# Two attention stages with two heads per step, probabilities scaled before the product, and values as stationary operand

### Which function is being tuned?

```python
def _L1_attn_ref(x, Wq, bq, Wk, bk, Wv, bv, Wu, bu):        # second attention: 8 heads of 64
    scores = einsum('bihe,bjhe->bhij', q, k) / sqrt(e)
    scores = where(j >= i, -inf, scores)                    # strictly causal
    scores = where(i == 0, 0.0, scores)
    att = softmax(scores, axis=-1)
    att = where(i == 0, 0.0, att)                           # row 0 attends to nothing
    out = einsum('bhij,bjhe->bihe', att, v).reshape(b, t, h * e)
    return out @ Wu + bu

def _L2_ffn_ref(x, ...):                                    # routed block: 4 heads of 16, 2 key/value heads
    h = _rmsnorm(x, ln1_w)
    q, k, v = ...                                           # rotary turn of q and k
    scores = einsum('bhtd,bhsd->bhts', q, k) / sqrt(HD)     # causal
    y = einsum('bhts,bhsd->bhtd', softmax(scores), v)
    x = x + y @ wo.T
    ...                                                     # then a mixture of experts
```

### What does the change do?

Both stages now use Flow. A step is a Pair: two heads whose 64 channel rows lie in the lower and upper half of the partitions, so that each score product multiplies 64 rows and keys need no zeroed half (the routed block keeps two key planes with zeros for its two 32-row heads of a half). ScalarE sums each row of exponentials as it writes them, the vector engine inverts the sums, GpSimd multiplies the probabilities by them before the transposition, and the moves of transposed probabilities are divided between ScalarE and the vector engine. The value product has the values as its stationary operand and the probabilities moving; two heads of 64 channels (or four of 32 columns in the routed block) stand in column groups of the array. Its result is already channels by tokens, so the transposition of the output goes. Jobs of the next group (projections) and of this one (value products, output) have places among the steps.

```diff
 second_attention
-        kT = ctx.enter_context(nc.sbuf_tensor("a1_kT", [P, 2, 4, NTOK], F32))
-        prepare(K, [vt[:, :, :, C:C + 1]], [kT[C:P, 0, :, :], kT[0:C, 1, :, :]])
...
+        def kjob(u, c):
+            return ("act", lambda pe, b, g: pe.matmul(b[:, :], K.W("a1_k")[:, c * P:(c + 1) * P], x, start=True, stop=True),
+                    lambda a, b, g: a.activation(kT[u][:, c, :], b[:, :], ACT.Identity, bias=K.W("a1_kb")[:, c:c + 1]))
...
+        def pvjob(u, s, mp):
+            def mm(pe, b, g):
+                f = flow[0]
+                f.wait_turned(pe, g, 3 * s + 1 + mp)
+                f.wait_all_moved(pe, "val", g)
...
+                for a in range(2):
+                    m = 2 * mp + a
+                    for t, blk, kb, at in ((3 * s, m, 0, 0), (3 * s + 1 + mp, 2 * a, 0, P), (3 * s + 1 + mp, 2 * a + 1, 1, P)):
+                        for p in range(2):
+                            ins = pe.matmul(b[C * p:C * p + C, a * SEQ + at:a * SEQ + at + P], vt[u][:, 2 * s + kb, 2 * m + p, :],
+                                            f.pT[:, f.slot(u, t, f.RT), p, blk * P:(blk + 1) * P],
+                                            start=first[p], stop=True, skip_group_check=True)
...
+                return a.activation(oT[:, 2 * mp:2 * mp + 2, s * SEQ:(s + 1) * SEQ], b[:, :].rearrange("p (m q) -> p m q", m=2), ACT.Copy)
...
+        place = {("val", 0): (0, 0), ("val", 1): (0, 1), ("val", 2): (0, 2), ("val", 3): (1, 0), ("front", 0): (-5, 2),
+                 ("proj", 0): (-4, 0), ("proj", 1): (-4, 1), ("proj", 2): (-4, 2), ("proj", 3): (-3, 0), ("proj", 4): (-3, 2),
+                 ("proj", 5): (-2, 0), ("proj", 6): (-2, 2), ("proj", 7): (-1, 0),
+                 ("pv", 0): (4, 1), ("pv", 1): (5, 1), ("pv", 2): (7, 1), ("pv", 3): (8, 1), ("tail", 0): (9, 1)}
...
+                sets[u].append(Pair(early(0, s), early(1, s), [(0, 512, strict4)], [(0, M, P)]))
+                sets[u] += [Pair(late(0, s, mp), late(1, s, mp), [(SEQ * a + P, P, strict) for a in range(2)], [(0, 2, SEQ)]) for mp in range(2)]
+        flow[0] = Flow(K, ctx, front, sets, jobs, place, 2, turned=6, scaled=True, gone=[K.W("row0")[:, 0:1], None, None] * 2,
+                       marks={"stats": (0, -1), "norm": (0, 2)})
...
-    attention_stage(K, "a1", 2, front, make)
+    flow_stage(K, 2, front, make)
 second_routed_attention
...
+                for kb in range(2):
+                    for n in range(H):
+                        ins = pe.matmul(b[32 * n:32 * n + 32, kb * P:SEQ], vt[u][:, 2 * s + kb, n // 2, :],
+                                        f.pT[:, f.slot(u, 2 * s + n % 2, f.RT), n // 2, 2 * kb * P:SEQ + kb * P],
+                                        start=kb == 0, stop=True, skip_group_check=True)
...
+        place = {("pv", 0): (4, 2), ("front", 0): (-3, 2), ("proj", 0): (-2, 0), ("proj", 1): (-2, 1), ("pv", 1): (6, 1),
+                 ("proj", 2): (-2, 2), ("proj", 3): (-1, 0), ("proj", 4): (-1, 1), ("tail", 0): (7, 2)}
...
+                for n in range(2):
+                    sets[u].append(Pair(unit(0, n, s), unit(1, n + 2, s), [(0, P, causal), (SEQ, P, causal)], [(0, 1, P), (P, 1, SEQ)]))
+        flow[0] = Flow(K, ctx, front, sets, jobs, place, 2, turned=4, scaled=True,
+                       marks={"stats": (0, -1), "norm0": (0, 1), "norm1": (1, 0)})
...
-    piped_stage(K, 5, front, 5, make)
+    flow_stage(K, 5, front, make)
 lay_out
-    put("r2_o", [(0, 0, f("L2_ffn_wo").T)])
+    put("r2_o", [(32 * n, 0, f("L2_ffn_wo").T[16 * n:16 * n + 16]) for n in range(4)])
```

More of the change, by code:

```diff
@@ L1674, in make @@
     def make(ctx):
-        H = 8
-        qT = ctx.enter_context(nc.sbuf_tensor("a1_qT", [P, 4, NTOK], F32))
-        kT = ctx.enter_context(nc.sbuf_tensor("a1_kT", [P, 2, 4, NTOK], F32))
-        vt = values(ctx, nc, H, C)
-        osb = ctx.enter_context(nc.sbuf_tensor("a1_o_sb", [P, GT, H * C], F32))
-        prepare(K, [vt[:, :, :, C:C + 1]], [kT[C:P, 0, :, :], kT[0:C, 1, :, :]])
-        x = K.xU[:, :]
-        def qjob(c):
-            return ("vec", lambda pe, b, i: pe.matmul(b[:, :], K.W("a1_q")[:, c * P:(c + 1) * P], x, start=True, stop=True),
-                    lambda v, b, i: v.tensor_scalar(qT[:, c, :], b[:, :], K.W("a1_qb")[:, c:c + 1], 0.125, ALU.add, ALU.mult))
@@ L1688, in kjob @@
[L1688 to L1695, removed]
-                                                    K.W("a1_vb").rearrange("p (h c) -> p h c", h=H), ALU.add))
@@ L1697, in make @@
-        jobs = [f(c) for c in range(4) for f in (qjob, kjob, vjob)]
-        o5 = osb[:, :, :].rearrange("p j (m a c) -> p j m a c", m=4, a=2)
-        us, q0 = [], []
+        H, M = 8, 4
+        qT, kT, vt = [], [], []
+        for u in range(2):
+            qT.append(ctx.enter_context(nc.sbuf_tensor(f"a1_qT{u}", [P, M, NTOK], F32)))
+            kT.append(ctx.enter_context(nc.sbuf_tensor(f"a1_kT{u}", [P, M, NTOK], F32)))
+            vt.append(ctx.enter_context(nc.sbuf_tensor(f"a1_values{u}", [P, GT, H, C], F32)))
@@ new lines, in make, with qjob @@
+        oT = ctx.enter_context(nc.sbuf_tensor("a1_outT", [P, M, NTOK], F32))
+        y = ctx.enter_context(nc.sbuf_tensor("a1_out", [P, GT, C], F32))
+        added = K.count("tail_vec")
+        added.stage(1)
+        x = K.xU[:, :]
+        flow = [None]
+        def qjob(u, c):
+            return ("vec", lambda pe, b, g: pe.matmul(b[:, :], K.W("a1_q")[:, c * P:(c + 1) * P], x, start=True, stop=True),
+                    lambda v, b, g: v.tensor_scalar(qT[u][:, c, :], b[:, :], K.W("a1_qb")[:, c:c + 1], 0.125, ALU.add, ALU.mult))
@@ new lines, in kjob, with vjob @@
+        def kjob(u, c):
+            return ("act", lambda pe, b, g: pe.matmul(b[:, :], K.W("a1_k")[:, c * P:(c + 1) * P], x, start=True, stop=True),
+                    lambda a, b, g: a.activation(kT[u][:, c, :], b[:, :], ACT.Identity, bias=K.W("a1_kb")[:, c:c + 1]))
+        def vjob(u, j):
+            return ("vec", lambda pe, b, g: pe.matmul(b[:, :], K.xU[:, j * P:(j + 1) * P], K.W("a1_v"), start=True, stop=True),
+                    lambda v, b, g: v.tensor_tensor(vt[u][:, j, :, :], b[:, :].rearrange("p (h c) -> p h c", h=H),
+                                                    K.W("a1_vb").rearrange("p (h c) -> p h c", h=H), ALU.add))
@@ new lines, in pvjob, with mv @@
+        def pvjob(u, s, mp):
[3 more added lines that the diff above has]
+                f.wait_all_moved(pe, "val", g)
+                K.settle(pe)
+                first = [True] * 2
+                for a in range(2):
[5 more added lines that the diff above has]
+                                            start=first[p], stop=True, skip_group_check=True)
+                            first[p] = False
+                return ins
+            def mv(a, b, g):
+                f = flow[0]
+                if f.runs(g - 1):
+                    a.wait_ge(f.ready["tail"].sem, f.ready["tail"].after(g - 1, 1))
+                return a.activation(oT[:, 2 * mp:2 * mp + 2, s * SEQ:(s + 1) * SEQ], b[:, :].rearrange("p (m q) -> p m q", m=2), ACT.Copy)
+            return ("act", mm, mv)
@@ new lines, in product, with add @@
+        def product(pe, b, g):
+            flow[0].wait_all_moved(pe, "pv", g)
+            K.settle(pe)
+            for j in range(GT):
+                for m in range(M):
+                    ins = pe.matmul(b[:, j * C:(j + 1) * C], oT[:, m, j * P:(j + 1) * P], K.W("a1_o")[:, m * C:(m + 1) * C],
+                                    start=m == 0, stop=m == M - 1, skip_group_check=True)
+            return ins
+        def add(v, b, g):
+            dest = K.hgroup(g)
+            v.tensor_tensor(y[:, :, :], b[:, 0:GT * C].rearrange("p (j c) -> p j c", j=GT), rows(K.W("a1_ob"), GT, C), ALU.add)\
+                .then_inc(added.sem, 1)
+            v.wait_ge(added.sem, added.after(g, 1))
+            K.settle(v)
+            return v.tensor_tensor(dest, dest, y[:, :, :], ALU.add)
@@ new lines, in make @@
+        jobs = {"front": [[("act", None, None)]] * 2,
+                "proj": [[f(u, c) for c in range(M) for f in (qjob, kjob)] for u in range(2)],
+                "val": [[vjob(u, j) for j in range(GT)] for u in range(2)],
+                "pv": [[pvjob(u, s, mp) for s in range(2) for mp in range(2)] for u in range(2)],
+                "tail": [[("vec", product, add)]] * 2}
+        place = {("val", 0): (0, 0), ("val", 1): (0, 1), ("val", 2): (0, 2), ("val", 3): (1, 0), ("front", 0): (-5, 2),
+                 ("proj", 0): (-4, 0), ("proj", 1): (-4, 1), ("proj", 2): (-4, 2), ("proj", 3): (-3, 0), ("proj", 4): (-3, 2),
+                 ("proj", 5): (-2, 0), ("proj", 6): (-2, 2), ("proj", 7): (-1, 0),
+                 ("pv", 0): (4, 1), ("pv", 1): (5, 1), ("pv", 2): (7, 1), ("pv", 3): (8, 1), ("tail", 0): (9, 1)}
@@ L1714, in make, with early, late @@
[L1714 to L1717, removed]
-    attention_stage(K, "a1", 2, front, make)
+        sets = [[], []]
+        for u in range(2):
+            def early(p, s):
```

(77 more changed lines are left out.)

12 lines of the change are left out of this document (removed).

### What does the profiler show before the change?

One profiled execution on the slowest core, in us unless ns is written; L12 is line 12 of the kernel. 1 busy time (PEld: TensorE's weight loads), 2 busy tenths in 40 slices (PEclk: granted clock), 3 DMA queues, 4 the chain that ended last, 5 costly groups with the idle time before them and its releaser, 6 DMA issues. The chain is left out here.

```text
span 9883.9 us, 185729 instructions
## 1 busy us (share of the span) xinstructions
PE 8321.5 (84%) x56883; PEld 6112.2 (62%) x56883; DVE 5753.9 (58%) x16173; ACT 4391.2 (44%) x10755; POOL 2016.9 (20%) x2233
## 2 busy tenths in 40 slices
PE   2777999899999899999932699978888888778998
PEld 0555777777777666666622466656665655445776
DVE  1555777554455566766644566655556676554554
ACT  0222444455555566766711488833333333223443
POOL 5112555100000000000023355410002222101222
PEclk9667999999999999999966799988888999667999
DMA  1000000000000000000000000000000000000000
GB/s 27 0 0 0 0 0 0 0 0 0 0 0 0 12 1 2 1 2 1 1 0 0 1 0 0 0 0 0 0 0 0 0 0 0 0 0 0 0 0 17
DMA packets 22402, 16.85 MB, mean 2 GB/s; under 512 B 20784, under 2 KB 20912, under 8 KB 21680
## 3 DMA queue, kind: packets, MB, share of 16 engines
q1 hardware_dynamic: 18096, 13.49, 0.4%
q0 software_dynamic: 4096, 0.27, 0.1%
HBM read 9.55 MB, written 4.19 MB: 1 GB/s over the span
## 5 line engine op out<-in xcount | busy, mean ns | idle before, releaser
L2430 PEld LDWEIGHTS bank<-weights,f_hidden 128*128 128x128 f32 x10240 | 1250.7, 194 | 297.3 <-DVE f_weighted L2651 147.1
L2430 PE MATMUL bank<-weights,f_hidden 128*128 128x64 f32 x10240 | 1321.9, 277 | 0.0
L221 POOL TENSOR_SCALAR rwork<-mv 128x4 f32<-128x4 f32 x370 | 84.3, 228 | 5049.1 <-DVE mv L197 4940.6
L2406 PE MATMUL bank<-f_xT,weights 64*128 64x512 f32 x3624 | 1007.3, 648 | 108.6 <-DVE f_hidden L2660 58.3
L2488 ACT ACTIVATE f_hidden<-bank,weights 128x512 f32<-128x512 f32 x1032 | 652.5, 683 | 973.1 <-PE bank L2406 973.1
L572 ACT ACTIVATE probs<-bank,negmax 128x128 f32<-128x128 f32 (+1 forms) x1546 | 548.7, 418 | 1137.0 <-DVE negmax L546 698.1
L1349 DVE TENSOR_REDUCE negmax<-bank 128x2 f32<-128x512 f32 (+2 forms) x1280 | 754.9, 631 | 415.7 <-PE bank L1323 410.2
L530 PE MATMUL bank<-values,probsT 128*128 128x65 f32 (+1 forms) x5132 | 737.3, 288 | 69.8 <-ACT probsT L581 68.6
L530 PEld LDWEIGHTS bank<-values,probsT 128*128 128x128 f32 x5132 | 704.6, 212 | 133.6 <-ACT probsT L581 114.6
L2528 POOL TENSOR_TENSOR f_sum<-f_sum,f_weighted 128x512 f32<-128x512 f32 x416 | 526.8, 1266 | 1252.5 <-DVE f_weighted L2651 1248.0
L546 DVE TENSOR_REDUCE negmax<-bank 128x4 f32<-128x512 f32 (+2 forms) x906 | 424.5, 495 | 477.2 <-PE bank L513 433.0
(11 more groups left out here) (331 smaller groups left out, 15634.3 us busy)
## 6 DMA issues: line engine op xcount, KB each, us to landing
out<-h SPq DMA_DIRECT2D x8, 512.0 KB, 6.7
turn_rows<-in_turns,ids POOLq DMA_INDIRECT x128, 2.4
weights<-in_image SPq DMA_DIRECT2D x1, 1296.0 KB, 8.0
weights<-in_image SPq DMA_DIRECT2D x1, 1284.5 KB, 15.1
weights<-in_image SPq DMA_DIRECT2D x1, 1240.0 KB, 8.9
weights<-in_image SPq DMA_DIRECT2D x1, 1189.0 KB, 11.5
masks_in<-in_masks SPq DMA_DIRECT2D x1, 960.0 KB, 4.9
weights<-in_image SPq DMA_DIRECT2D x1, 816.5 KB, 5.3
```

What stands on the lines that cost most here:

```text
L2406: return pe.matmul(out[:, :], w[r, (c // 2) * P:(c // 2 + 1) * P], xs[u][r, :], start=True, stop=True)
L2430: ins = pe.matmul(bank[:, at:at + C], hT[:, c % R, j * P:(j + 1) * P], self.w2[:, w * C:(w + 1) * C], start=(opens and j == 0 and e == 0) ...
```

### How fast was the old version?

| | |
|---|---|
| median of 3 runs | 9929.32 us (9876.79 to 16667.43) |
| profiled execution | 9886.03 us, span 9883.9 us |
| TensorE, VectorE, ScalarE, GpSimd busy | 84%, 58%, 44%, 20% of the span |

### Faster or slower?

Change in run time: -5.7%.

The changed kernel takes 9336.44 us (median of 4 runs, 9329.07 to 9336.78) against 9912.64 us before (median of 4): a ratio of 0.9428, 95% interval 0.9396 to 0.946. One of the four runs of before, at 16667.43 us, was disturbed; the ratio leaves it out, and the other three have a median of 9895.95 us. The profiled executions are 9334.3 us long after and 9883.9 us before, 549.6 us apart.

What follows compares the result with a forecast made beforehand. The chain of waits within a group was taken to set both stages' time, close to TensorE's work in second attention. Gains of 320 us there and 190 us in routed attention, together 510 us, gave 9380 us, between 9200 and 9640.

Steps and rivals of the forecast that it cites:

- Second attention is bound by TensorE, before and after: Second attention: the chain of waits within a group sets the time, close to TensorE's own work, busy 96% before.
- its time per group: Second attention: 37.5 us per group of four tiles after the change, against 47.6 before, a gain of 320 us.
- TensorE's own sum: Second attention: TensorE's work per group, priced by the difference in matmul columns from the third attention, about 36 us.
- The ScalarE term: Second attention: ScalarE's exponentials take 22 us a group, 31 with its moves; at the third attention's share, 37.
- Two column groups side by side: Second attention: value products in two column groups instead of the third attention's four, priced at 2.6 us more a group.
- The routed attention, 25 us a group forecast: Routed attention: 25 us per group against 30.8 before, with no engine full, a gain of 190 us.
- the granted clock would fall: Routed attention: a TensorE with less to do may be granted a lower clock; no size of its own.
- The 19 us that would stay on the vector engine: Routed attention: VectorE keeps about 19 us a group for rotary parts, maxima and half the transposed copies.
- the guess of the waits on top: Routed attention: GpSimd and ScalarE sums join the chain; with VectorE's 19 us and a possibly lower clock, 25 us a group.
- The strongest way to the other side: Serial steps: second attention at 58 us a group loses 330 us, routed gains nothing, 10,220 us; slower by over 2%: 0.04.

### Why was the prediction right, and where it was wrong?

The kernel became 5.7% faster because second attention was bound by TensorE (busy 96% of the stage) and the change cut TensorE's work there from 45.9 to 34.4 us a group of four tiles (963.40/21 and 687.54/20), above all by letting the value products and the scores of two heads run side by side. That stage gave 402.8 of the 549.6 us between the two profiled executions.

- **The total** was forecast at 9380 us, 9200 to 9640; 9336.44 us was measured. That it came so near is in part luck, as two errors pulled against each other: second attention gave 403 us where 320 were forecast, the routed attention 131 where 190 were.
- **Second attention is bound by TensorE, before and after.** This step held. TensorE's busy share went from 96% to 98%, and putting back a piece of TensorE's old cost lengthened the stage by what that piece took in TensorE's timeline. With the two heads' value products put one after the other, 3.7 us a group came back, 119 us in the stage, and the kernel took 9448.3 us. With scores over 128 rows again, the stage grew by 125 us, 9 us of it for filling keys with zeros, and the kernel took 9489.6 us. These two halves of "two heads side by side" account for about 235 of the 403 us. By TensorE's timeline the new value products and scores save somewhat more against the old ones, 4.4 and 4.1 us a group or 141 and 132 us. The output transpositions that went are worth 1.9 us a group, about 60 us; less idle time of TensorE (1.7 us a group before, 0.6 after) some 35; and the granted clock, which before fell to 0.50 for some us in 7 of the 32 groups and after did not, 22. These last three were not tried by themselves.
- **The step that mis-sized this stage was its time per group**: 37.5 us forecast, 35.0 measured. TensorE's own sum, 36 us, was near. The ScalarE term was wrong: 31 us a group, and 37 at the busy share that it had in the third attention; measured were 422.57/20 = 21.1. The forecast added the mean durations of exponentials (482 and 416 ns) and of accumulator reads (236 ns) as if they came one after the other. In this stage the two exponential rows, the accumulator reads and the moves of transposed probabilities alone sum to 148.7 + 109.7 + 140.5 + 70.6 = 469.5 us in a stretch where the engine was busy 422.57, so records of ScalarE overlap. The trace of the kernel before showed it already: in the third attention, from 5600 to 6400 us, exponentials and accumulator reads sum to 598.8 us and make 770 with the row below, taken in that stretch, in which the engine was busy 671.87, or 23.2 us a group.

```profile
L2228 ACT ACTIVATE a_kT<-bank,weights 32x512 f32<-32x512 f32 x228 | 154.3, 677 | 27.7 <-PE bank L2227 25.6
```

The forecast then divided a sum of rows by a share of busy time, two measures that do not go together.
- **Two column groups side by side were counted as half the time.** The saving was smaller: 24 value products took 1.46 us with the column groups alternating and 2.39 one group after the other, a factor of 1.6; a late pair of scores (two heads, 128 queries against 256 keys) took 1.06 us in row halves and 1.73 with full rows, also 1.6.
- **The routed attention, 25 us a group forecast, took 27.3.** That no engine would be full and that the granted clock would fall (from 0.88 with TensorE busy 82% of the stretch to 0.81 at 71%, means between its levels of 1.2 and 2.4 GHz) held. The 19 us that would stay on the vector engine were met in part by luck: 425.29/22 = 19.3 were measured, but 425.93/25 = 17.0 with the scaling on GpSimd cut short. What failed is the guess of the waits on top. The scaling on GpSimd joined the chain, as forecast (TensorE's matmuls waited 0.8 us a group for scaled probabilities, its weight loads 0.6), and vector instructions beside it took longer, which was not in the sum: per-partition scalings of the normalisation took 500 and 531 ns instead of 309 and 249, the rotary turn of the queries 1013 instead of 692. With the scaling cut to one column a segment, so that most probabilities stayed unscaled, the stage took 24.0 us a group and the kernel 9228.5 us. With products on a scratch tile put in the scaling's place, which nothing waits for, the kernel took 9280.2 us, so GpSimd's work alone took back about half of that gain. The rest is the shorter chain or the clock, which rose from 0.81 to 0.89 with the short scaling; these were not separated. The Trainium skill states in "SBUF — State Buffer", "Who interferes with whom", that a vector instruction with two inputs in SBUF contends with a GpSimd instruction that reads SBUF, that one in a two-port mode contends with GpSimd too, and that a reduction never does. The traces agree: a row reduction stood at 420 ns in every variant, also with the scratch products running beside it. Besides, the transposition of the next group's rows was placed before those rows were ready, and TensorE stood 4.2 us a group for it; with it and the projections behind it one place later in the program, TensorE stood 3.1 us and the kernel took 9270.7 us.
- **The strongest way to the other side**, exponentials, scaling and transposing of the probabilities in series in each of six steps a group (a step is one pair of heads' scores), 58 us a group in second attention, did not occur. Of 700 us there, TensorE's weight loads waited 3.4 us for scaled probabilities; with steps of 35.0/6 = 5.8 us, the lag of two steps was enough. Its sum was too high as well: exponentials of 22 us a group are 3.7 us a step and not 5.7, which with 2.1 and 1.7 makes 45 us a group, less than the 47.6 before.

### What carries over to other kernels?

Where TensorE is full and products use half its rows or half its columns, let neighbours in program order lie in different halves: the order alone was worth 119 us here for the value products, without one instruction fewer. Price an engine by its busy time per unit of work, not by the sum of its rows' means. Work moved to an idle GpSimd is not free for the vector engine beside it: look at the mean times of vector instructions that GpSimd's new work will meet. Place a job of TensorE where its data are already there: one place later for a transposition and the projections behind it was worth 66 us here.

### What was not expected of the hardware?

Row halves overlapped even when four score records of 256 columns of one head came before four of the other (1.08 us against 1.06 alternating), but not when eight of 128 columns came before eight (1.87 against 1.32, and 1.78 with full rows); column groups lost their overlap when twelve came before twelve (2.39 against 1.46). The granted clock of the kernel before fell to 0.50 for some us in 7 of 32 groups, each time behind a wait of 1.04 us that every group had. A GpSimd product on a scratch tile that no engine waits for stretched a small vector instruction of four columns from 170 to 484 ns, and one of 256 columns from 426 to 719, while a reduction beside them kept its 420 ns.
